# Attention with the steps reordered, values two steps behind, and 12 of 20 squares turned by VectorE

## What was changed

VectorE and DRAM turn 12 squares of a step (`LATE_SQUARES`), TensorE the other 8 (`EARLY_SQUARES`), except in the last step, which is turned by TensorE as before. The product with the values goes from one step behind the scores to two, and stands right behind the scores. On TensorE keys and queries now come ahead of the turns, the output projection behind them. ScalarE does the exponentials of tiles 3, 2 and 1 first, then keys and queries, then the evictions of the turns, then tile 0. VectorE divides by the sums, of step i - 2, right behind the maxima, ahead of its turns; the split of keys and queries stands ahead of the sum to the output and the new layernorm work.

```diff
...
         probs_t = lot(20 * P)
-        turned = probs_t[:, 12 * P:20 * P]
-        EACH = 2 * QT * BLOCK
+        EARLY_SQUARES = [(0, 0), (0, 1), (0, 2), (1, 1)]
+        LATE_SQUARES = [(1, 2), (2, 2), (0, 3), (1, 3), (2, 3), (3, 3)]
+        turned = probs_t[:, 8 * P:20 * P]
+        EACH = 2 * len(LATE_SQUARES) * BLOCK
         LATE_IN = range(YRING - P // BLOCK * EACH // (R * D), YRING)
...
                 engine.wait_ge(semaphore, value)
-        S_USES, PT_USES, PT_ACT, V_PAIRS = 3, 3, 3, 4
+        S_USES, EXPS, PT_USES, PT_ACT, V_PAIRS = 3, 4, 2, 2, 4
         def number_of(engine, table, n, most_it_can_be):
...
                 return (RING_B, RING_A, RING_C, RING_B, RING_A)[g]
-            return (RING_C, *LONG)[g]
+            return LONG[g]
         def four_turned(g):
...
         def long_block(h):
-            return turned.rearrange("p (j h k s) -> p h k j s", h=2, k=QT, s=BLOCK)[:, h]
-
-        def late_square(i, h, k):
-
-            if i == STEPS - 1:
-                return turned[:, (h * QT + k) * P:(h * QT + k + 1) * P]
-            return late_t.rearrange("p (g h k s) -> p h k g s", h=2, k=QT, s=BLOCK)[:, h, k]
+            return turned.rearrange("p (j h n s) -> p h n j s", h=2, n=len(LATE_SQUARES), s=BLOCK)[:, h]
+
+        def late_squares(h, *which):
+
+            first, behind = which[0], which[-1] + 1
+            return late_t.rearrange("p (g h n s) -> p h n g s", h=2, n=len(LATE_SQUARES), s=BLOCK)[:, h, first:behind:max(1, behind - first - 1)]
+
+        def long_probs(i, h):
+
+            return probs[i % 2][h][:, P_COL[2] + P:P_COL[QT - 1] + QT * P]
         def route_step(b):
...
                 act.activation(v_sb[c // QT % 2][:, c % QT, :], ring, ACT.Copy).then_inc(v_ready, 1)
-            def exps(i, use, tiles):
-                act.wait_ge(max_ready, S_USES * i + use + 1)
-                for t in tiles:
-                    for h in range(2):
-                        ins = act.activation(prob_tile(i, h, t), prob_tile(i, h, t), ACT.Exp, scale=-1.0,
-                                             bias=neg_max[i % 2][:, h, t:t + 1], accum_out=row_sum[i % 2][:, h, t:t + 1])
+            def exps(i, t):
+                act.wait_ge(max_ready, S_USES * i + min(QT - t, S_USES))
+                for h in range(2):
+                    ins = act.activation(prob_tile(i, h, t), prob_tile(i, h, t), ACT.Exp, scale=-1.0,
+                                         bias=neg_max[i % 2][:, h, t:t + 1], accum_out=row_sum[i % 2][:, h, t:t + 1])
                 ins.then_inc(exp_done, 1)
             def transposed(i):
                 wait(act, z_ps, i)
-                for g in (0, 1, 2) if i < STEPS - 1 else (0, 2, 3):
+                for g in (0, 1) if i < STEPS - 1 else (0, 2, 3):
                     act.wait_ge(pt_ps, PT_USES * i + g + 1)
-                    if g == 3:
+                    if g == 2:
                         act.wait_ge(turned_stored, stored_long(STEPS - 1))
...
                         high_w(1, 0)
-                    exps(i, 0, [3])
-                    if i > 0:
-                        transposed(i - 1)
-                    if i == STEPS - 1:
-                        high_x(1, 0)
+                    exps(i, 3)
+                    exps(i, 2)
+                    exps(i, 1)
                     if i + 1 < STEPS:
...
                         take_q(i + 1)
-                    exps(i, 1, [2])
+                    if i > 0:
+                        transposed(i - 1)
+                    exps(i, 0)
+                    if i == STEPS - 1:
+                        high_x(1, 0)
                     if s == TURN_STEP and b + 1 < BATCH:
...
                         take_gates(U1 + counted(i))
-                    exps(i, 2, [1, 0])
                 relu(1, 0)
...
             def maxima(i, use, tiles):
                 dve.wait_ge(s_ps, S_USES * i + use + 1)
-                wait(dve, exp_done, S_USES * (i - 1))
+                wait(dve, exp_done, EXPS * (i - 1))
                 wait(dve, pt_ps, PT_USES * (i - 1))
...
             def invert(i):
-                dve.wait_ge(exp_done, S_USES * (i + 1))
+                dve.wait_ge(exp_done, EXPS * (i + 1))
                 wait(dve, inv_stored, 16 * (i - 1))
...
             def turn_long(i):
-                dve.wait_ge(exp_done, S_USES * i + 1)
+                dve.wait_ge(exp_done, EXPS * i + 2)
                 wait(dve, turned_stored, stored_long(i))
                 for h in range(2):
-                    ins = dve.transpose(long_block(h), prob_tile(i, h, QT - 1).rearrange("p (k j s) -> p k j s", k=QT, s=BLOCK))
+                    ins = dve.transpose(long_block(h), long_probs(i, h).rearrange("p (n j s) -> p n j s", n=len(LATE_SQUARES), s=BLOCK))
                 ins.then_inc(turned_ready, 1)
             def last_transposed(g):
...
                     b, s = divmod(i, PAIRS)
+                    maxima(i, 0, [3])
                     if i > 0:
                         invert(i - 1)
-                    maxima(i, 0, [3])
                     maxima(i, 1, [2])
                     maxima(i, 2, [1, 0])
+                    if i > 1:
+                        divide_by_sums(i - 2)
                     if i < STEPS - 1:
                         turn_long(i)
+                    if i == STEPS - 2:
+                        finish(work)
+                    go_on(work, 4)
+                    if i + 1 < STEPS:
+                        split_k(i + 1)
+                        split_q(i + 1)
                     if s == (1 if b > 0 else 2):
...
                         work = chain_of(work, norms(b))
-                    if i == STEPS - 2:
-                        finish(work)
-                    go_on(work, 4)
-                    if i + 1 < STEPS:
-                        split_k(i + 1)
-                        split_q(i + 1)
                     go_on(work, 2)
...
                     go_on(work, 5)
-                    if i > 0:
+                    if i == STEPS - 1:
                         divide_by_sums(i - 1)
...
             def transposes(i):
-                squares = [(h, k, t) for h in range(2) for k in range(QT - 1) for t in range(k, QT - 1)]
+                squares = [(h, k, t) for h in range(2) for k, t in EARLY_SQUARES]
                 if i == STEPS - 1:
+                    squares = [(h, k, t) for h in range(2) for k in range(QT - 1) for t in range(k, QT - 1)]
                     squares += [(h, k, QT - 1) for h in range(2) for k in range(QT)]
                 for g in range(len(squares) // 4):
-                    if i < STEPS - 1:
-                        if g == 1:
-                            pe.wait_ge(max_ready, S_USES * (i + 1) + 1)
-                    else:
+                    if i == STEPS - 1:
                         if g == 1:
...
             def attend(i):
                 pe.wait_ge(v_ready, QT * (i // V_PAIRS + 1))
-                pe.wait_ge(pt_act, PT_ACT * (i + 1))
                 def value(k, h):
...
                     return v_sb[i // V_PAIRS % 2][:, k, col:col + DH]
-                for k in range(QT - 1):
+                def add(k, h, tiles, squares, start=False, stop=False):
+                    return pe.matmul(RING_C[h * DH:(h + 1) * DH, tiles.start * P:tiles.stop * P], value(k, h), squares, start=start, stop=stop)
+
+                if i < STEPS - 1:
+                    pe.wait_ge(pt_act, PT_ACT * (i + 1))
                     for h in range(2):
-                        m = slice(h * DH, (h + 1) * DH)
-                        pe.matmul(RING_C[m, k * P:(QT - 1) * P], value(k, h),
-                                  probs_t[:, h * 6 * P + PT_COL[k]:h * 6 * P + PT_COL[k] + (QT - 1 - k) * P], start=(k == 0), stop=False)
-                if i == STEPS - 1:
+                        add(0, h, range(0, 3), probs_t[:, h * 4 * P:h * 4 * P + 3 * P], start=True)
+                    for h in range(2):
+                        add(1, h, range(1, 2), probs_t[:, h * 4 * P + 3 * P:(h + 1) * 4 * P])
+                    pe.wait_ge(late_loaded, 16 * (i + 1))
+                    for h in range(2):
+                        add(0, h, range(3, 4), late_squares(h, 2))
+                    for k in range(1, 3):
+                        for h in range(2):
+                            add(k, h, range(2, 4), late_squares(h, k - 1, k + 2))
+                    for h in range(2):
+                        ins = add(3, h, range(3, 4), late_squares(h, 5), stop=True)
+                else:
+                    pe.wait_ge(pt_act, PT_ACT * i + 3)
+                    for k in range(QT - 1):
+                        for h in range(2):
+                            first = h * 6 * P + PT_COL[k]
+                            add(k, h, range(k, QT - 1), probs_t[:, first:first + (QT - 1 - k) * P], start=(k == 0))
                     pe.wait_ge(pt_dve, 2)
-                else:
-                    pe.wait_ge(late_loaded, 16 * (i + 1))
-                for k in range(QT):
-                    for h in range(2):
```

(25 more changed lines are left out.)

## What the kernel has to compute

```python
x = x + 0.5 * experts(layernorm(x))     # the best 2 of 8 experts for each token
x = x + attention(layernorm(x))
x = x + 0.5 * experts(layernorm(x))

def attention(x):
    q, k, v = (einsum('ahe,bce->bach', W, x) for W in (W_Q, W_K, W_V))
    scores = einsum('bach,baCh->bacC', k, q)          # [batch, head, token of k, token of q]
    masked = where(tril(ones((n, n))), scores, -1e10)
    attn = softmax(masked / 8)                        # over the last axis
    z = einsum('bacC,baCh->bach', attn, v)
    return einsum('aeh,bach->bce', W_O, z)
```

## Where the time went without the edit

| | |
|---|---|
| median of 3 runs | 929.97 us (929.48 to 934.57) |
| time of the profiled execution, and its span | 935.36 us, 933.6 us |
| TensorE, VectorE, ScalarE busy in the span | 95%, 83%, 75% |
| mean granted TensorE clock | 0.991 |
| eight consecutive steps of the attention, 501.36 to 573.8 us | 72.44 us, 9.05 us a step |
| traffic of DMA | 157.43 MB, mean 169 GB/s |

### Its profile

The page is one execution under the profiler, slowest core; times in us unless marked ns, Lnnn a source line. Parts: engine busy times, 40 slices in busy tenths (PEclk is TensorE's granted clock), DMA queues, the critical chain, the costliest instruction groups (busy, mean ns, idle before and its releaser), DMA issues.

```text
span 933.6 us, 25311 instructions
## 1 busy us (share of the span) xinstructions
PE 889.4 (95%) x7882; PEld 780.1 (84%) x7882; DVE 779.1 (83%) x3083; ACT 704.8 (75%) x2040; POOL 279.6 (30%) x328
## 2 busy tenths in 40 slices
PE   7899998989999999999999999999999998998995
PEld 6789998867777888787888787888888787998995
DVE  7868887778789889789889889989988987785666
ACT  3677766587878787778787878788787877886881
POOL 5777203142120112221312221310200102667452
PEclk9999999999999999999999999999999999999998
DMA  9778556156666676655566656565555564556658
GB/s 248 217 211 260 178 156 192 60 138 147 157 159 171 144 194 153 167 145 170 148 176 137 183 133 183 144 172 149 156 151 143 157 182 139 162 158 208 205 154 239
DMA packets 141300, 157.43 MB, mean 169 GB/s; under 512 B 35328, under 2 KB 108832, under 8 KB 141168
## 3 DMA queue, kind: packets, MB, share of 16 engines
q1 hardware_dynamic: 128256, 135.53, 52.5%
q0 software_dynamic: 8352, 18.17, 7.3%
q10 hardware_dynamic: 4560, 2.12, 0.8%
HBM read 97.53 MB, written 58.23 MB: 167 GB/s over the span
## 4 chain that ended last, share of the span: by engine, by line
PE 32%; ACT 26%; DVE 16%; DMA 13%; issue 9%; SPq 2%; POOL 1%; DVEq 0%; POOLq 0%; ACTq 0%
ACT arena L1126 16%; PE psum L2380 11%; DVE arena L1955 6%; ACT arena L1136 4%; DMA y_all<-turned_dram 4%; PE psum L2331 3%; PE psum L2332 3%; PE psum L2333 3%; DMA inv_dram<-inv_sum 2%; PE psum L2353 2%; PE psum L2495 2%; PE psum L2343 2%; ACT arena L1120 2%; ACT k_hi L1115 2%; ACT q_hi L1111 2%
## 5 line engine op out<-in xcount | busy, mean ns | idle before, releaser
L1126 ACT ACTIVATE arena<-arena,neg_max 128x512 f32<-128x512 f32 (+3 forms) x512 | 283.3, 568 | 115.8 <-DVE neg_max L1955 115.8
L1955 DVE CUSTOM_DVE_ANT_0 arena<-psum,causal 128x512 f32<-128x512 f32 (+3 forms) x512 | 213.3, 482 | 2.2 <-PE psum L2495 2.2
L1069 ACT ACTIVATE arena<-psum,b_t 128x256 f32<-128x256 f32 (+1 forms) x336 | 120.9, 443 | 39.1 <-PE psum L2333 28.7
L871 POOL DMA_INDIRECT arena<-y_tiles,y_at x64 | 61.2, 957 | 274.1 <-PE psum L2495 190.7
L2380 PE MATMUL psum<-w_sb,arena 128*128 x1136 | 142.3, 277 | 0.1
L2380 PEld LDWEIGHTS psum<-w_sb,arena 128*128 128x128 f32 x1136 | 135.9, 194 | 0.3 <-issue 0.3
L852 POOL DMA_INDIRECT x_slots<-xr,slot x64 | 61.9, 967 | 232.5 <-PE psum L2495 187.8
L1985 DVE TENSOR_TENSOR arena<-psum,arena 128x512 f32<-128x512 f32 x64 | 69.0, 1077 | 52.1 <-PE psum L2559 39.8
L1126 ACT ACTIVATION_READ_ACCUMULATOR arena<-arena,neg_max 128x1 f32 x512 | 104.6, 204 | 0.0
L1136 ACT ACTIVATE arena<-psum 128x512 f32<-128x512 f32 x192 | 99.1, 583 | 0.3 <-PE psum L2536 0.3
L2550 PE MATMUL psum<-arena 128*64 128x384 f32 (+2 forms) x768 | 97.0, 388 | 0.6 <-ACT arena L1136 0.6
(11 more groups left out here) (363 smaller groups left out, 2007.1 us busy)
## 6 DMA issues: line engine op xcount, KB each, us to landing
turned_dram<-arena SPq DMA_DIRECT2D x252, 128.0 KB
y_all<-turned_dram SPq DMA_DIRECT2D x63, 512.0 KB, 5.2
arena<-inv_dram SPq DMA_DIRECT2D x128, 128.0 KB, 3.5
w_raw<-in_L_ffn_W_dram SPq DMA_DIRECT2D x60, 256.0 KB
xg<-x_slots SPq DMA_DIRECT2D x43, 144.0 KB
arena<-in_L_ffn_W_dram SPq DMA_DIRECT2D x24, 256.0 KB
arena<-y_rows SPq DMA_DIRECT2D x16, 256.0 KB, 4.7
y_tiles<-y_all SPq DMA_DIRECT2D x27, 128.0 KB, 2.0
```

What stands on the lines that cost most here:

```text
L1069: ins = act.activation(h_t[side(f, n)][:, k, 0:rows], H_BANKS[side(f, n)][k // 2][:, k % 2 * rows:(k % 2 + 1) * rows], ACT.Relu, bias=b1_t ...
L1126: ins = act.activation(prob_tile(i, h, t), prob_tile(i, h, t), ACT.Exp, scale=-1.0, bias=neg_max[i % 2][:, h, t:t + 1], accum_out=row_sum[ ...
L1955: ins = dve.tensor_tensor_reduce(out=prob_tile(i, h, t), in0=score_tile(t, h), in1=causal[:, SEQ - (t + 1) * P:SEQ], scale=-1.0, scalar=-2 ...
```

## A guess before measuring

TensorE was taken to set the pace before; afterwards VectorE in heavy steps, with the load's loop at 8.4 to 9.4 us. Steps averaging 9.15 us, 0.1 us more, add 6 us over 62 steps: 936 us, between 916 and 951 us.

## On the chip

The kernel now needs 2.1% more time.

The changed kernel takes 952.27 us (median of 9 runs, 947.08 to 953.38) against 930.86 us: 1.0212 times the time before, with an interval of 1.0191 to 1.0233. It is slower by some 20 us, just outside the range of the prediction.

A forecast was written before the change was run, and what follows sets the result against it.

The forecast's parts named there:

- half the steps at 9.4 and half at 8.9 us give 9.15 us: Attention loop: mean step of heavy and light steps after the change, 0.1 us more than before, 6 us over 62 steps.
- a loop of 8.4 to 9.4 us: Turned squares: the 768 KB load, 6.5 to 7.5 us, starts after its buffer's readers; products and issue add 1.9 us.
- That TensorE sets the pace before: Attention loop before the change: TensorE busy for nearly all of a 9.05 us step, whether VectorE's work is heavy or light.
- That TensorE's saving is 0.45 us a step: TensorE in the attention loop: loses four of twelve turns, worth 0.45 us; its floor falls to about 8.6 us.
- That VectorE's turns grow by 0.65 us: VectorE in the attention loop: two turns taking 1.30 us together grow by half, adding 0.65 us a step.
- That the heavy steps become VectorE's while the light ones don't: Attention loop: uneven VectorE work makes heavy steps 9.49 us, longer than before, while its work in light ones is 7.71 us.
- That the light steps would miss TensorE's floor: Light steps: division and longer turn precede the key split; 7.71 us plus 0.8 us first scores plus handovers, about 8.8 us.
- The way to the other side: VectorE's small work moves to light steps, every step nears 8.82 us, about 916 us; chance of faster 0.32.

## Looking back

### Why the prediction was wrong

The direction was right (slower), and so was a part of the mechanism, VectorE's longer turns in the heavy steps; the size was too small: 6 us forecast, some 20 us measured, 952.27 us just beyond a range that ended at 951 us.

The main cause of the outcome: four squares a step went from TensorE to VectorE and DRAM, and cost more there than they saved. TensorE's saving is real. With the new order, TensorE's four squares less (and ScalarE's one eviction less), but VectorE's turns as short and the traffic as small as before, the kernel took 917.73 us, 0.9889 of the time before; with the new order alone it took 1.0038. So four squares less are worth some 14 us (0.0149 of 930 us). VectorE's longer turns took back 20 us of it when added alone (917.73 to 937.39 us) and 1.6% when the traffic was already there (1.0049 to 1.0212). The larger traffic took 1.6%, some 15 us, when added alone (0.9889 to 1.0049) and 1.1% on top of the longer turns (1.0101 to 1.0212). The new order by itself costs 0.4%. One way through these ratios: 1.0038 for the order, less 0.0149, plus 0.0212 for the turns, plus 0.0111 for the traffic, is the 1.0212 measured.

Two steps of the forecast failed, the second with the larger part of the miss:

- The sum "half the steps at 9.4 and half at 8.9 us give 9.15 us" was too small. From reciprocal to reciprocal, eight steady steps of the changed kernel take 75.0 us, 9.38 us each: the four heavy ones 10.16, 9.72, 9.57 and 9.44 us, 9.72 us on average, the four light ones 9.04 us. The forecast took 8.84 us, in a window cut to the mean length, for VectorE's work in a heavy step; in the heaviest step, cut from mark to mark, it was 9.41 us of 9.58 us, so that step had hardly any room for longer turns. (Its own 8.84 + 0.65 us also made 9.49 us, where the sum took 9.4 us.) The base was off as well: eight windows of about 9.05 us each had been taken for steps, while eight steady steps before sum to 73.5 us, 9.19 us each. So a steady step lost 0.19 us, not 0.1 us; over 62 steps that is 12 us and not 6 us.
- The larger traffic got no term of its own. The forecast had the load of 768 KB close a loop of 8.4 to 9.4 us, a possible bound on each step. In the steady batch it bounds nothing (75.0 us with it, 75.1 us with a third less of it). It costs 1.1%, some 10 us, in single steps and at the end of the attention, and there by the store as well as by the load: the queue's wait for the store to land is 17.0 us in 400 us, against 1.1 us with a third less traffic, and in the last two steps TensorE waits 2.6 us for the load, against 0.8 us. The slow steps go in part with a lower granted clock of TensorE (mean 0.982, against 0.994 with less traffic); how the 10 us divide between the waits and the clock stays open.

The other steps, point by point:

- That TensorE sets the pace before: true of five steps in eight only. In the kernel before, with 0.73 us of idle turns added to VectorE and nothing else, the heaviest step went from 9.58 to 10.25 us and the two behind it grew by 0.6 us each, while the light one stayed (9.37 and 9.38 us). With the change VectorE took over more: the wait of TensorE's loads of weights for the low part of the queries went from 0.8 us in 400 us to 45.2 us.
- That TensorE's saving is 0.45 us a step: right. Its busy time in eight steps fell from 9.16 to 8.75 us on average.
- That VectorE's turns grow by 0.65 us: measured 0.53 us (1.83 less 1.30 us for the pair). This erred to the slow side and hid a part of the miss.
- That the heavy steps become VectorE's while the light ones don't, so that the uneven work decides: right, as the steps above show.
- That the light steps would miss TensorE's floor because the division now stands ahead of the splits: the figure (8.8 us) was near the lightest ones, 8.73 and 8.85 us, but the reason was wrong. In the light step of 8.86 us TensorE is busy throughout, and VectorE waits 1.35 us for the scores. Putting VectorE's turns behind the splits was no cure: that kernel took 964.65 us, with the next maxima late, VectorE waiting 18.6 us in 400 us for ScalarE's keys and the store starting later.
- The way to the other side, that VectorE's small work would spread to the light steps and give 916 us, didn't come: the small work stayed in the steps that start it.

The page "VectorE: DVE Perf Modes" of the Trainium skill, section "The three transpose paths", says that VectorE turns only blocks of 32x32, each for itself, and its section "Rules for kernel authors" sends a full 128x128 turn to TensorE where the result may go to PSUM. The runs agree for this kernel: the blocks' way through DRAM cost 10 to 15 us, beside 15 to 20 us of VectorE's own time, where TensorE's four squares cost 14 us.

### What to carry to other kernels

When work moves off the engine that shows as busy all through a step, look at the other engine's busy time step by step, between two marks that recur in the trace, not in windows cut to the mean length: here a share of 83% hid a step with 0.17 us of room. Whether an engine sets the pace of a step can be tried by adding idle work to it, as was done here with 0.73 us on VectorE: the steps that grow are its own. Where VectorE's blocks go through DRAM, the price is its own time plus a store, a load and their waits. In this kernel the two parts were of like size, 15 to 20 and 10 to 15 us, and with either taken away alone the kernel stayed slower than before (1.0049 and 1.0101); only with both taken away did TensorE's saving show (0.9889).

### What the runs showed that was not expected

- Half as many squares again in the store and load (768 KB instead of 512 KB), 33 MB in 950 us (168.56 against 135.53 MB on that queue), cost 10 to 15 us while the DMA engines showed a busy share of only 0.75 from 250 to 775 us (0.60 before).
- TensorE's clock fell to its lower level (1.2 GHz, a granted clock of 0.50 from 515 to 517 us) for short stretches in the changed kernel; over one step of 11.02 us it was 0.89. Ahead of that stretch TensorE had waited 1.88 us for the queries; the changed kernel with 512 KB in the store and load has waits of up to 1.9 us for the same as well, and no such stretch in the attention in its profiled execution. Why one falls and the other doesn't isn't shown.
- At the end of the loop the larger load costs most: the last step shown took 13.8 us against 9.34 us with 512 KB, for there the products of two steps follow each other and the second waits for a load that can only be issued behind the first (2.6 us against 0.8 us). The wait explains less than half of the difference. Behind it the granted clock was 0.50 from 792 to 794 us, and the 16 products that had waited took 2.83 us against 1.52 us.
